# Half of the first group's second layer moved ahead of the last first layer, in a DLRM tower on eight cores

## The chip, the cores and the metric

The kernel runs on the 8 cores of one Trainium2 chip. Each core handles 256 of the 2048 samples and needs nothing from the others. The metric is the device time in microseconds of the slowest core; the kernel before takes 124.19 us, the median of three runs (124.02 to 124.39).

## The reference, cut to what matters

Each sample gathers 26 rows of 64 numbers from tables in memory. Rows and a dense vector become an interaction, which is normalised to 384 numbers `z`; together with the 256 dense numbers it goes through three dense layers. The change concerns those alone:

```python
z = _L0_rec_ref(r_dense_t, e, ..., 384)             # (2048, 384 that are not masked)
h = jnp.concatenate([z, r_dense_t], axis=1)
h = jnp.maximum(h @ W_top1 + b_top1, 0.0)           # layer 1, 512 wide
h = jnp.maximum(h @ W_top2 + b_top2, 0.0)           # layer 2, 256 wide
y = h @ W_top3                                      # layer 3, 1 wide
```

All numbers are 32-bit floats.

## The kernel before

Every engine has its instruction list written out by hand, in one block per engine; they meet through semaphores alone. What stands in a list is done in that order.

The 256 samples of a core come in five blocks of 64, 64, 64, 32 and 32 samples. Blocks 0 and 1 form group 0 (128 samples), blocks 2, 3 and 4 form group 1 (128 samples). GpSimd gathers the rows piece by piece; from those, unit by unit, the other engines make the interaction; a block is then normalised, transposed by TensorE (`transpose_z`) and scaled into `zT`. ScalarE does the scaling for blocks 0, 1, 2 and 4 (`copy_zT`, line 818, three instructions each), VectorE for block 3 (`scale_zT`, line 1118).

The three layers run per group on TensorE. The dense share of layer 1 lies ready in `hpart` and is put into PSUM first (`seed_first`, `seed_last`). Then:

- `layer1(g, m)`, line 522: three products of 128x128 weights by 128 samples for the m-th quarter of the 512 outputs. Each product of this size is two TensorE records in the trace, so `layer1(1, 0)` and `layer1(1, 1)` are 12 records. `layer1(1, 0)` waits for all `zT` of group 1. The results of m = 0, 1 go to the bank `p_c[0]`, of m = 2, 3 to `p_z[0]`.
- `layer2_first(m)`, line 532: the m-th half of layer 2 of group 0, four products (8 records) into the bank `p_m`. Its input `h1` comes from `relu1_first` on VectorE (line 1124).
- `layer2_last(m, half)`, line 546: layer 2 of group 1, in halves of two products (4 records), into `p_z[1]` (m = 0) and `p_c[1]` (m = 1). `half` 0 needs `relu1_low` (ScalarE, line 831), `half` 1 needs `relu1_high` (VectorE, line 1129).
- `layer3(g)`, line 563: two products (4 records) with weights of one column. `layer3(0)` needs `relu2_first` (VectorE, line 1136, two instructions, both halves of `h2` of group 0) and writes into `p_m`; `layer3(1)` needs `relu2_low` (ScalarE, line 836) for its first product and `relu2_high` (VectorE, line 1141) for its second.
- `copy_y(g)`, ScalarE, line 841, brings the outputs of group g to SBUF. After both, SyncE writes the 256 outputs to memory with one DMA (line 332).

The end of the three lists before, after group 1's last transpose:

- TensorE (lines 727 to 739): `layer2_first(0)`, `transpose_z(4)`, `layer1(1, 0)`, `(1, 1)`, `(1, 2)`, `layer2_last(0, 0)`, `layer1(1, 3)`, `layer2_last(1, 0)`, `layer2_first(1)`, `layer2_last(0, 1)`, `layer2_last(1, 1)`, `layer3(0)`, `layer3(1)`.
- ScalarE: `copy_zT(4)`, `relu1_low`, `relu2_low`, `copy_y(0)`, `copy_y(1)`.
- VectorE: `relu1_first`, `out_stats(4)`, `scale_zT(3)`, `relu1_high`, `relu2_first`, `relu2_high`.

Of the kernel before, what the change touches and what calls it, by code (L numbers as in the profile page):

```python
# [70 lines left out]
def group_samples(g):  # L71
    return BLOCK_FROM[GROUPS[g][0]], sum(BLOCK_SIZES[n] for n in GROUPS[g])
# [37 lines left out]
def build(nc, A, out):  # L110
    with ExitStack() as ctx:
# [6 lines left out]

        ids_sb = sb("ids_sb", [P, 2, STREAMS * TILES], I32)
        packs = {n: sb(n, [P, sum(w for _, w in cols)]) for n, cols in PACKS.items()}  # L120
        view = {}
        for n, cols in PACKS.items():
# [178 lines left out]
        def h1_at(g, m):  # L301
            size = group_samples(g)[1]
            at = m * size if g == 0 else m % 2 * size
            return h1_bank[g][m // 2][:, at:at + size]

        def h2_at(g, m):
            size = group_samples(g)[1]
            at = m * size if g == 0 else 0
            return h2_bank[g][m][:, at:at + size]
# [52 lines left out]
        def _(pe):  # L362
# [108 lines left out]
            def transpose_z(n):  # L471

                pe.wait_ge(s_zn, n + 1)
                size = BLOCK_SIZES[n]
                if size == 64:
                    pe.transpose(out_bank[n][:, 0:P], z[n][:, 0:P], ident)
                    last = pe.transpose(out_bank[n][:, P:P + size], z[n][0:size, P:2 * P], ident[0:size, 0:size])
                else:
                    last = pe.transpose(out_bank[n][:, 0:ZL * size], z[n][0:ZL * size, :],
                                        ident[0:ZL * size, 0:ZL * size])  # L480
                last.then_inc(s_zT_in, 1)
# [34 lines left out]
            def layer1(g, m):  # L516
                if m == 0:
                    pe.wait_ge(s_zT, (2, 4)[g])
                    if g == LAST:
                        pe.wait_ge(s_zTv, 1)  # L520
                for j in range(ZL):
                    last = pe.matmul(h1_at(g, m), w1[:, j, m * P:(m + 1) * P], zT[g][:, j, :], start=False,  # L522
                                     stop=(j == ZL - 1), skip_group_check=True)
                if m == 3 or g == LAST and m == 1:
                    last.then_inc(s_h1_in[g], 1)

            def layer2_first(m):
                if m == 0:
                    pe.wait_ge(s_h1, 1)
                    pe.wait_ge(s_top, 16)  # L530
                for j in range(H1 // P):
                    last = pe.matmul(h2_at(0, m), w2[:, j, m * P:(m + 1) * P],  # L532
                                     h1[0][:, j, :], start=(j == 0), stop=(j == H1 // P - 1), skip_group_check=True)
                if m == 1:
                    last.then_inc(s_h2_in[0], 1)

            def layer2_last(m, half):
                if m == 0 and half == 0:
                    pe.wait_ge(s_h1_low, 1)
                    pe.wait_ge(s_zst, 2 * UNITS)  # L540
                if m == 1 and half == 0:
                    pe.wait_ge(s_t, 2 * UNITS)
                if m == 0 and half == 1:
                    pe.wait_ge(s_h1_high, 1)
                for j in (2 * half, 2 * half + 1):
                    last = pe.matmul(h2_at(LAST, m), w2[:, j, m * P:(m + 1) * P],
                                     h1[LAST][:, j, :], start=(j == 0), stop=(j == H1 // P - 1), skip_group_check=True)
                if half == 1:
                    last.then_inc(s_h2_in[LAST], 1)
# [7 lines left out]
            def layer3(g):  # L557
                size = group_samples(g)[1]
                pe.wait_ge((s_h2, s_h2_low)[g], 1)
                for j in range(H2 // P):  # L560
                    if g == LAST and j == 1:
                        pe.wait_ge(s_h2_high, 1)
                    last = pe.matmul(h2_bank[g][0][0:1, 0:size], w3[:, j:j + 1], h2[g][:, j, :], start=(j == 0),
                                     stop=(j == H2 // P - 1))
                last.then_inc(s_y_in[g], 1)
# [160 lines left out]
            transpose_z(3)  # L726
            layer2_first(0)
            transpose_z(4)
            layer1(1, 0)
            layer1(1, 1)  # L730
            layer1(1, 2)
            layer2_last(0, 0)
            layer1(1, 3)
            layer2_last(1, 0)
            layer2_first(1)
            layer2_last(0, 1)
            layer2_last(1, 1)
            layer3(0)
            layer3(1)
        @blk.scalar  # L740
        def _(act):
# [71 lines left out]
            def copy_zT(n):  # L813
                g = next(g for g, blocks in enumerate(GROUPS) if n in blocks)
                size, at = BLOCK_SIZES[n], BLOCK_FROM[n] - group_samples(g)[0]
                act.wait_ge(s_zT_in, n + 1)
                for j, run in enumerate(RUNS[size]):
                    last = act.activation(zT[g][:, run, at:at + size], out_bank[n][:, j * size:(j + 1) * size],
                                          ACT.Identity, scale=gbl[:, 0, run:run + 1], bias=gbl[:, 1, run:run + 1])
                last.then_inc(s_zT, 1)  # L820
# [8 lines left out]
            def relu1_low():  # L829
                act.wait_ge(s_h1_in[LAST], 1)  # L830
                act.activation(h1[LAST][:, 0:2].rearrange("p m s -> p (m s)"),
                               h1_bank[LAST][0][:, 0:2 * group_samples(LAST)[1]], ACT.Relu).then_inc(s_h1_low, 1)

            def relu2_low():
                act.wait_ge(s_h2_in[LAST], 1)
                act.activation(h2[LAST][:, 0, :], h2_at(LAST, 0), ACT.Relu, bias=b2[:, 0:1]).then_inc(s_h2_low, 1)

            def copy_y(g):
                first, size = group_samples(g)
                act.wait_ge(s_y_in[g], 1)  # L840
                act.activation(y[0:1, first:first + size], h2_bank[g][0][0:1, 0:size], ACT.Copy).then_inc(s_y, 1)
# [188 lines left out]
            norm_out(4)  # L1030
            copy_zT(4)
            relu1_low()
            relu2_low()
            copy_y(0)
            copy_y(1)
        @blk.vector
        def _(dve):
# [67 lines left out]
            def out_stats(n):  # L1105

                dve.wait_ge(s_o_in, n + 1)
                link(dve.bn_stats(lst[n][:], out_bank[n][:, 0:block_shape(n)[3]]))
                dve.memset(carrier[:, BLOCKS + n:BLOCKS + n + 1], 0.0)
                link(dve.bn_aggr(lmv[n][:], lst[n][:]))  # L1110
                dve.scalar_tensor_tensor(out=lsq[n][:], in0=lmv[n][:, 0:1], scalar=lmv[n][:, 0:1],
                                         in1=lmv[n][:, 1:2], op0=ALU.mult, op1=ALU.add).then_inc(s_lsq, 1)

            def scale_zT(n):
                size, at = BLOCK_SIZES[n], BLOCK_FROM[n] - group_samples(LAST)[0]
                dve.wait_ge(s_zT_in, n + 1)
                for j, run in enumerate(RUNS[size]):
                    last = dve.tensor_scalar(zT[LAST][:, run, at:at + size], out_bank[n][:, j * size:(j + 1) * size],
                                             gbl[:, 0, run:run + 1], gbl[:, 1, run:run + 1], ALU.mult, ALU.add)
                last.then_inc(s_zTv, 1)  # L1120
# [6 lines left out]
            def relu1_high():  # L1127
                dve.wait_ge(s_h1_in[LAST], 2)
                dve.tensor_scalar(h1[LAST][:, 2:4].rearrange("p m s -> p (m s)"),
                                  h1_bank[LAST][1][:, 0:2 * group_samples(LAST)[1]], 0.0, None,  # L1130
                                  ALU.max).then_inc(s_h1_high, 1)

            def relu2_first():
                dve.wait_ge(s_h2_in[0], 1)
                for m in (0, 1):
                    last = dve.tensor_scalar(h2[0][:, m, :], h2_at(0, m), b2[:, m:m + 1], 0.0, ALU.add, ALU.max)
                last.then_inc(s_h2, 1)

            def relu2_high():
                dve.wait_ge(s_h2_in[LAST], 2)  # L1140
                dve.tensor_scalar(h2[LAST][:, 1, :], h2_at(LAST, 1), b2[:, 1:2], 0.0, ALU.add,
                                  ALU.max).then_inc(s_h2_high, 1)
# [172 lines left out]
            relu1_first()  # L1315
            out_stats(4)
            scale_zT(3)
            relu1_high()
            relu2_first()
            relu2_high()  # L1320

# [82 lines left out]
```

## Time and profile before

| | before |
|---|---|
| median of 3 runs | 124.19 us (124.02 to 124.39) |
| profiled execution, its own time | 123.77 us |
| span of that execution, slowest core | 121.9 us |
| spans of the eight cores | 120.8 to 121.9 us |
| mean granted TensorE clock of a core | 0.972 to 0.986 |
| PE, DVE, ACT, POOL busy | 79%, 55%, 47%, 64% |

PE is TensorE's matmul row, DVE VectorE, ACT ScalarE, POOL GpSimd. The span is the time from the first to the last instruction of a core in the profiled execution, and 1.87 us of the device time lie around it. The end of a matmul is modelled by the profile, and consecutive matmuls overlap: a start-to-start distance says more than a duration. The granted clock is a share of TensorE's full clock: 1.00 is 2.4 GHz, 0.50 is 1.2 GHz.

### The profile page before, as it was taken

What the parts mean: (1) busy time and instruction counts of PE and PEld (TensorE: products, weight loads), DVE (VectorE), ACT (ScalarE), POOL (GpSimd) and SP (SyncE); (2) the same over time, 40 slices, a digit from 0 to 9 for tenths busy, and PEclk for the clock granted to TensorE, in tenths of its full rate; (3) what the DMA queues carried; (4) which work ended last, traced back from release to release, by engine and by line L of the source; (5) the groups of instructions that cost most, each with busy time, mean ns of one, the idle gap of its engine ahead of it and who ended that gap; (6) DMA issues with size and microseconds to landing.
All of it is one profiled execution on the core that took longest, in us unless ns stands there. A gap on an engine that the chain in (4) does not pass through costs nothing.

```text
span 121.9 us, 2461 instructions; the slowest of 8 cores (120.8 to 121.9 us)
## 1 busy us (share of the span) xinstructions
PE 96.6 (79%) x891; PEld 66.3 (54%) x891; DVE 66.7 (55%) x171; ACT 57.6 (47%) x171; POOL 78.3 (64%) x107
## 2 busy tenths in 40 slices
PE   0037167999746997988996699989799999998793
PEld 0026014353532875774545575657496785886792
DVE  0489795761851266166328808828539765564031
ACT  3100231116295865663627637279366667356302
POOL 4177889888889888889888898888890000000000
PEclk9999999999996579999999999999999999999999
DMA  2951291110860611110111011111010000000000
GB/s 68 183 167 22 85 359 46 22 22 11 249 231 18 198 26 22 22 20 18 22 22 20 13 27 22 22 22 26 12 22 11 8 0 0 8 0 5 0 0 0
DMA packets 2974, 6.22 MB, mean 51 GB/s; under 512 B 1233, under 2 KB 1490, under 8 KB 2706
## 3 DMA queue, kind: packets, MB, share of 16 engines
q1 hardware_dynamic: 866, 3.60, 8.9%
q0 software_dynamic: 1664, 1.71, 7.5%
q10 hardware_dynamic: 432, 0.76, 2.2%
q8 instruction: 7, 0.11, 0.4%
q14 instruction: 5, 0.04, 0.1%
HBM read 6.06 MB, written 0.00 MB: 50 GB/s over the span
## 4 chain that ended last, share of the span: by engine, by line
POOL 57%; PE 23%; issue 9%; DMA 6%; DVE 2%; ACT 1%; POOLq 0%
POOL rows L349 38%; POOL spacer L356 19%; DMA rows<-table_in,idx 3%; DMA ids_sb<-ids_in 3%; PE p_z L422 2%; PE p_rt L459 2%; PE p_u L395 2%; PE p_c L410 2%; PE p_m L532 1%; PE p_c L522 1%; PE p_m L522 1%; PE p_z L522 1%; PE p_rt L445 1%; PE p_q L459 1%; PE p_u L459 1%
## 5 line engine op out<-in xcount | busy, mean ns | idle before, releaser
L349 POOL DMA_INDIRECT rows<-table_in,idx x52 | 51.0, 980 | 12.7 <-issue 9.0
L356 POOL MEMSET spacer<- 128x512 f32 x48 | 26.1, 544 | 0.1
L410 PE MATMUL p_c<-usb,wcg 128*128 128x512 f32 (+1 forms) x36 | 19.1, 625 | 2.4 <-ACT usb L760 2.4
L1072 DVE TENSOR_REDUCE cvar<-csq 128x16 f32<-128x512 f32 (+1 forms) x18 | 11.2, 625 | 15.0 <-ACT csq L775 14.7
L395 PE MATMUL p_u<-mix,rows_n 128*128 128x192 f32 (+4 forms) x66 | 11.1, 309 | 4.0 <-DVE rows_n L1063 2.6
L760 ACT ACTIVATE usb<-p_u 64x512 f32<-64x512 f32 (+1 forms) x18 | 9.8, 544 | 8.2 <-PE p_u L395 7.9
L775 ACT ACTIVATE csq<-p_c 128x512 f32<-128x512 f32 (+1 forms) x18 | 9.8, 547 | 7.8 <-PE p_c L410 7.6
L395 PEld LDWEIGHTS p_u<-mix,rows_n 128*128 128x128 f32 x66 | 9.7, 190 | 6.7 <-DVE rows_n L1063 5.3
L1080 DVE TENSOR_TENSOR tx<-p_c,crstd 128x512 f32<-128x512 f32 (+1 forms) x18 | 11.2, 625 | 3.0 <-ACT crstd L783 1.7
L422 PEld LDWEIGHTS p_z<-tx 128*64 128x64 f32 x256 | 10.1, 142 | 3.1 <-issue 1.0
L422 PE MATMUL p_z<-tx 128*64 128x68 f32 x256 | 11.6, 233 | 0.0
L379 PEld LDWEIGHTS p_q<-gram,rowsT 128*128 128x128 f32 x52 | 8.1, 225 | 5.6 <-ACT rowsT L747 5.3
L379 PE MATMUL p_q<-gram,rowsT 128*128 128x128 f32 x52 | 9.9, 328 | 1.3 <-ACT rowsT L747 1.3
L410 PEld LDWEIGHTS p_c<-usb,wcg 128*128 128x128 f32 x36 | 6.0, 203 | 6.3 <-ACT usb L760 3.1
L1052 DVE TENSOR_TENSOR prod<-p_q,rows 128x384 f32<-128x384 f32 (+3 forms) x11 | 5.2, 471 | 6.8 <-PE p_q L379 6.6
L790 ACT ACTIVATE zst<-p_z 128x256 f32<-128x256 f32 (+1 forms) x18 | 6.4, 357 | 4.3 <-PE p_z L422 4.3
L753 ACT ACTIVATE rrstd<-rvar_e 128x6 f32<-128x6 f32 (+3 forms) x11 | 2.2, 204 | 12.3 <-DVE rvar_e L1057 10.4
L369 PEld LDWEIGHTS p_rt<-rows_pack,rows 128*128 128x128 f32 x26 | 3.6, 162 | 5.9 <-DMA rows<-table_in,idx 3.7
L369 PE MATMUL p_rt<-rows_pack,rows 128*128 128x128 f32 x26 | 5.8, 322 | 1.0 <-DMA rows<-table_in,idx 1.0
L595 PE MATMUL p_m<-rows_pack,wc 128*128 128x128 f32 x1 | 0.4, 448 | 7.6 <-DVE wc L1175 7.6
L1063 DVE TENSOR_TENSOR rows_n<-rows,rrstd 128x384 f32<-128x384 f32 (+3 forms) x11 | 5.2, 471 | 1.6 <-ACT rrstd L753 1.0
L588 PE MATMUL p_m<-wl,fold_w 128*64 128x512 f32 x10 | 6.0, 706 | 0.0
(162 smaller groups left out, 152.5 us busy)
## 6 DMA issues: line engine op xcount, KB each, us to landing
wl<-wl_in SPq DMA_DIRECT2D x1, 1280.0 KB
w<-w_in SPq DMA_DIRECT2D x1, 1280.0 KB
rows<-table_in,idx POOLq DMA_INDIRECT x52
w<-w_in SPq DMA_DIRECT2D x1, 512.0 KB
dense_pack<-dense_pack_in SPq DMA_DIRECT2D x1, 384.0 KB
rows_pack<-rows_pack_in ACTq DMA_DIRECT2D x1, 256.0 KB, 3.5
mix_pack<-mix_pack_in ACTq DMA_DIRECT2D x1, 247.0 KB
small_pack<-small_pack_in ACTq DMA_DIRECT2D x1, 238.5 KB
```

Of the source, the lines that this page charges most:

```text
L349: pool.indirect_dma_start(rows[:, t, h, :], None, A["table"], bass.IndirectOffsetOnAxis(ap=idx[:, n:n + 1], axis=0),).then_inc(s_landed[c] ...
L356: pool.memset(spacer[:], 0.0).then_inc(s_space, 1)
L369: last = pe.transpose(p_rt[:, n * P:(n + 1) * P], rows[:, lo + n, :, :].rearrange("p a d -> p (a d)"), ident)
L379: last = pe.matmul(p_q[:, n * P:(n + 1) * P], rowsT[:, n * P:(n + 1) * P], gram[:].rearrange("p a d -> p (a d)"), start=True, stop=True)
L395: last = pe.matmul(p_u[:, (a - FROM[k]) * PROJ:(b + 1 - FROM[k]) * PROJ], rows_n[:, t, :, :].rearrange("p a d -> p (a d)"), mix[:, t % PER ...
L410: pe.matmul(p_c[h][:, 0:w], wcg[:], usb[h][:, 0:w], start=True, stop=True).then_inc(s_c_in, 1)
L422: last = pe.matmul(p_z[h][half:half + 2 * PROJ, at:at + 2 * TW], pair[:, 0:2 * PROJ], pair, start=True, stop=True)
L760: act.activation(usb[h][0:D, 0:w], p_u[D * h:D * h + D, 0:w], ACT.Copy).then_inc(s_u, 1)
L775: act.activation(csq[h][:, 0:size], p_c[h][:, 0:size * PROJ].rearrange("p (a b) -> p a b", b=PROJ), ACT.Square, scale=float(PROJ) ** -0.5) ...
L790: act.activation(zst[:, lo:lo + size // GS, :, 0:PROJ], src[:, :, 0:2 * PROJ].rearrange("p g (a w) -> p g a w", a=2), ACT.Copy)
L1072: dve.tensor_reduce(cvar[h][:, 0:size], csq[h][:, 0:size], AX.X, ALU.add).then_inc(s_cvar, 1)
L1080: dve.tensor_tensor(tx[k % 2][:, half * h:half * h + half, 0:2 * PROJ].rearrange("p n (a w) -> p n a w", a=2), p_c[h][:, 0:size * PROJ].re ...
```

## The change

Three lists are reordered; no instruction is added, removed or altered. On TensorE, `layer2_first(1)` moves from behind `layer2_last(1, 0)` to behind `transpose_z(4)`, and `layer3(0)` takes the place it left. On ScalarE `copy_y(0)` moves ahead of `relu2_low`; on VectorE `relu2_first` moves ahead of `relu1_high`.

```diff
@@ -726,16 +726,16 @@
             transpose_z(3)
             layer2_first(0)
             transpose_z(4)
+            layer2_first(1)
             layer1(1, 0)
             layer1(1, 1)
             layer1(1, 2)
             layer2_last(0, 0)
             layer1(1, 3)
             layer2_last(1, 0)
-            layer2_first(1)
+            layer3(0)
             layer2_last(0, 1)
             layer2_last(1, 1)
-            layer3(0)
             layer3(1)
         @blk.scalar
         def _(act):
@@ -1030,8 +1030,8 @@
             norm_out(4)
             copy_zT(4)
             relu1_low()
+            copy_y(0)
             relu2_low()
-            copy_y(0)
             copy_y(1)
         @blk.vector
         def _(dve):
@@ -1315,8 +1315,8 @@
             relu1_first()
             out_stats(4)
             scale_zT(3)
+            relu2_first()
             relu1_high()
-            relu2_first()
             relu2_high()
```

## Rows read from the trace of the kernel before

**Rows 1.** The page: its head, the granted clock in 40 slices, the chain.
```profile
span 121.9 us, 2461 instructions; the slowest of 8 cores (120.8 to 121.9 us)
...
PEclk9999999999996579999999999999999999999999
...
POOL 57%; PE 23%; issue 9%; DMA 6%; DVE 2%; ACT 1%; POOLq 0%
```

**Rows 2.** The chain in order of time, 100 to 122 us: start, us, what.
```profile
112.34 0.10 PE p_u L479
112.44 0.03 issue
112.47 0.92 ACT zT L818 x3
...
117.34 0.89 PE p_m L532 x8
...
119.66 0.45 PE p_z L563 x4
```

**Rows 3.** Waits, 112 to 122 us: waiting instruction, releaser, total, times, longest.
```profile
DVE h L1129 <- PE p_z L522: 4.7, 1, 4.7
...
PE p_c L522 <- ACT zT L818: 1.0, 1, 1.0
```

**Rows 4.** Timeline of core 2 around the gap: start, duration, engine, line, operation.
```profile
111.26 1.08 PE L532 MATMUL p_m<-h,w 128*128 128x128 f32 x8
...
112.18 0.25 PE L479 MATMUL p_u<-rows_pack,z 96*128 96x96 f32 x1
112.47 0.92 ACT L818 ACTIVATE zT<-p_u,small_pack 128x32 f32<-128x32 f32 x3 [0.42 <-PE p_u L479]
...
113.44 1.60 PE L522 MATMUL p_c<-zT,w 128*128 128x128 f32 x12 [1.01 <-ACT zT L818]
...
115.08 0.38 ACT L831 ACTIVATE h<-p_c 128x256 f32<-128x256 f32 x1 [1.70 <-PE p_c L522]
...
115.55 0.68 PE L546 MATMUL p_z<-h,w 128*128 128x128 f32 x4
```

**Rows 5.** The same timeline, the last layers.
```profile
116.06 0.83 PE L522 MATMUL p_z<-zT,w 128*128 128x128 f32 x6
...
116.73 0.61 PE L546 MATMUL p_c<-h,w 128*128 128x128 f32 x4
116.93 0.42 DVE L1129 TENSOR_SCALAR h<-p_z 128x256 f32<-128x256 f32 x1 [4.72 <-PE p_z L522]
...
117.18 1.06 PE L532 MATMUL p_m<-h,w 128*128 128x128 f32 x8
...
118.07 0.61 PE L546 MATMUL p_z<-h,w 128*128 128x128 f32 x4
118.28 0.61 DVE L1136 TENSOR_SCALAR h<-p_m,small_pack 128x128 f32<-128x128 f32 x2 [0.92 <-PE p_m L532]
...
118.52 0.61 PE L546 MATMUL p_c<-h,w 128*128 128x128 f32 x4
118.72 0.37 ACT L836 ACTIVATE h<-p_z,small_pack 128x128 f32<-128x128 f32 x1 [3.26 <-PE p_z L546]
...
119.06 0.60 PE L563 MATMUL p_m<-h,small_pack 128*1 128x128 f32 x4
119.17 0.35 DVE L1141 TENSOR_SCALAR h<-p_c,small_pack 128x128 f32<-128x128 f32 x1 [0.28 <-PE p_c L546]
...
119.49 0.60 PE L563 MATMUL p_z<-h,small_pack 128*1 128x128 f32 x4
119.69 0.27 ACT L841 ACTIVATE y<-p_m 1x128 f32<-1x128 f32 x1 [0.61 <-PE p_m L563]
120.13 0.27 ACT L841 ACTIVATE y<-p_z 1x128 f32<-1x128 f32 x1 [0.17 <-PE p_z L563]
```

**Rows 6.** Stretches: window, length, busy us (count) of PE, PEld, DVE, ACT, POOL, PEclk, DMA.
```profile
112.40:113.45 1.05, 0.04 (x2) 0.02 (x1) 0.00 (x0) 0.92 (x3) 0.00 (x0) 1.00 0.00 0
```

**Rows 7.** Line 379, 41 to 44 us, the clock at half: duration min/median/max in ns.
```profile
L379 PE MATMUL p_q<-gram,rowsT x6: 421/421/584, 41.5 to 42.7; 128*128 128x128 f32 x6
```

**Rows 8.** Timeline of TensorE, 48 to 100 us: a wait that no semaphore explains.
```profile
69.69 1.36 PE L395 MATMUL p_u<-mix,rows_n 128*128 128x160 f32 x8 [1.16 <-issue]
```

## The prediction, made before the changed kernel was run

> **What bounds the kernel now.** I read the page from the top down and looked for the stretch the change lives in. The chain of the page is mostly GpSimd, which issues the gathers (57%), with 23% on TensorE [rows 1]. But the gathers are over long before the end, and every moved instruction runs in the last ten microseconds. So the share of 57% says nothing about this change; the chain in order of time does. There the last stretch is TensorE from instruction to instruction, with one exception: from 112.47 to 113.39 us the chain is not TensorE but the three ScalarE instructions that scale the last block into `zT` [rows 2]. The list of waits says the same from TensorE's side: the only wait of its matmul row in this stretch is 1.0 us, `layer1(1, 0)` for `zT` [rows 3]. In the stretch around it TensorE's matmul row is busy 0.04 of 1.05 us while the granted clock is 1.00, which is 2.4 GHz [rows 6]. The same list shows that VectorE idles 4.7 us in one piece before `relu1_high` [rows 3]. That is the shape of the case: a hole of one microsecond on the engine that sets the end, and behind it work that does not depend on what the hole waits for.
>
> **The measure that I use.** A record of this size ends 0.275 us after its start by the profile, but records follow each other much closer. The eight of `layer2_first(1)` start at 117.18 and the next group at 118.07: 0.89 us for eight, 0.111 each. The four of `layer3(0)` start at 119.06 and those of `layer3(1)` at 119.49: 0.43 us for four [rows 5]. These distances are what a group costs on TensorE's path.
>
> A second quantity is needed, the time from the end of a releasing instruction to the moment from which matmuls run at their pace. Three rows give it. `zT` ends at 113.39 and the first matmul starts at 113.44, but twelve records take 1.60 where eleven distances and a last record make 1.50, so the pace begins at about 113.54, which is 0.15 later. `relu1_low` ends at 115.46, the matmul starts at 115.55 and four records take 0.68 instead of 0.61: pace from 115.62, 0.16 later [rows 4]. `relu2_first` ends at 118.89 (118.28 and 0.61) and `layer3(0)` starts at 119.06 with the ordinary 0.60 for four: 0.17 later [rows 5]. I take 0.16.
>
> **Part 1: `layer2_first(1)` goes into the hole.** Its inputs are there: `h1` of group 0 and the weights were used by `layer2_first(0)` from 111.26 on [rows 4]. `transpose_z(4)` starts at 112.18; the eight records follow one distance behind it, from 112.29. The last then starts at 113.07 and ends at 113.34. `zT` is ready at 113.39 and pace begins at 113.54 in any case. A next record could have started at 113.18, so there is 0.36 us of slack up to 113.54. In the hole the group costs nothing; the cover is the scaling by ScalarE (0.92 us), and were that gone the group would cost its full 0.89 there and the move would bring nothing. ScalarE reads another bank (`p_u`) than TensorE writes now (`p_m`). What this costs ScalarE the trace doesn't show; the nearest row is `relu1_low`, 256 columns wide, which took 0.38 us at 115.08 with TensorE at work, against 0.31 (0.92 by three) for each of the `zT` instructions of 32 columns with TensorE idle [rows 4]. Put all of the difference down to TensorE and none to the width, and three instructions grow by 0.21 together; that is the upper end. I take zero, since the width explains the difference as well, and nothing below zero, since no instruction of ScalarE gets less to do. At the old place the move takes away 0.89.
>
> **Part 2: `layer3(0)` takes that place.** It costs 0.43 there, so `layer2_last(0, 1)` starts 0.89 - 0.43 = 0.46 earlier, at 117.61 instead of 118.07, if nothing else is late. What could be late is its own input: `relu1_high` ends at 117.35 (116.93 and 0.42), and with 0.16 that is 117.51 [rows 5]. It is 0.10 earlier than needed. Without `layer3(0)` there this wait would have ended last, so of the 0.43 only 0.33 are a real price. Where does its new input come from? `relu2_first` can start when `layer2_first(1)` ends, at about 113.38, and needs 0.61, so it ends at 113.99. Queued behind it on VectorE is `relu1_high`, which waits until 116.93: nearly 3 us of slack. Behind `layer3(0)` on TensorE stand `layer2_last(0, 1)` and everything after; its wait for `relu2_first` has the same 3 us to spare.
>
> **Part 3: `copy_y(0)` ahead of `relu2_low` on ScalarE.** Now it stands in front of an instruction on the path. `layer3(0)` starts at 117.18 and ends 0.60 later, at 117.78; the copy (0.27) runs from 117.82 to 118.09. `relu2_low` can start only when `layer2_last(0, 1)` is done, 117.61 + 0.61 + 0.04 = 118.26. So the copy is out of the way by 0.17. If it weren't, `relu2_low` has more room: its successor's second half waits for `relu2_high`, which comes later still. Cost zero. The rule that speaks against such moves is in the Trainium skill, TensorE: Matmul & The Clock Gate, Part 1, "Architectural detail", says that ScalarE and VectorE take their instructions strictly first in, first out, so a waiting instruction holds all behind it. By that rule both moved instructions could hold a relu; by the rows above the sum stays the same, since both finish before the one behind them can start.
>
> **Part 4: the end.** `layer2_last(1, 1)` moves from 118.52 to 118.06 and ends at 118.67. `relu2_high` (0.35) follows 0.04 later, as before, from 118.71 to 119.06. Before, nobody waited for it: TensorE was still busy with `layer3(0)`, and that group itself had started 0.10 later than the pace allows (119.06, where 118.52 + 0.44 = 118.96) since `relu2_first` ended only at 118.89 [rows 5]. Both go, 0.53 in all. In their place comes a new wait: `layer3(1)` does its first product early (`relu2_low` is done at 118.63) and then waits for `relu2_high`: 119.06 + 0.16 = 119.22 for the third record, 119.33 for the last, end at 119.60. `copy_y(1)` starts at 119.64 instead of 120.13. **The gain is 0.49 us.** So of the 0.89 us that leave the path, 0.43 come back with `layer3(0)`; at the end 0.53 leave and a new idle time of 0.50 enters, which nets 0.03. What follows, the copy of 0.27, one DMA of the same size and its wait, is unchanged, since SyncE waits for both copies and the second is the later one in both orders.
>
> Against the profiled execution: span 121.9 - 0.5 = 121.4, own time 123.77 - 0.49 = 123.28. That execution lies 0.42 below the median of the runs; the difference carries over, so the median is 124.19 - 0.49 = 123.70, or 0.39% less.
>
> **Bounds.** The delay after `relu2_high` decides. With the smallest start of the rows, 0.05 (`zT` to the first matmul), the gain is 0.60; with 0.17 and the extra 0.10 of a slow first record on top, it is 0.38. With the 0.21 on ScalarE's scaling as well it is 0.17. So 0.17 to 0.60 for the mechanism as described.
>
> On the price of a group the Trainium skill, TensorE: Matmul & The Clock Gate, "Back-to-back issue gap", gives about 81 ns for each pair of weight load and matmul at 128 columns. An estimate by it makes `layer3(0)` cost four times 0.081 = 0.32 and the gain 0.59, as `relu1_high` then ends last; the rows of this very line show 0.43.
>
> **The rivals.**
>
> *A, more: the waits on VectorE cost TensorE less than I take.* If `layer3(1)` went on 0.05 after `relu2_high`, its third record would start at 119.11, the last end at 119.49 and the copy start at 119.53: a gain of 0.60, 123.6 us. For it: the matmul behind `zT` was started after 0.05 [rows 4]. Against it: the wait that is most like this one, `layer3(0)` for a relu of VectorE with weights of one column, took 0.17 [rows 5].
>
> *B, little: the hole isn't as free as it looks.* The group would have to push `layer1(1, 0)`. Its slack is 0.36; the eight records would have to take 1.25 us rather than 0.89, or ScalarE would have to be held up by as much. The price is what exceeds it: an excess of 0.3 leaves a gain of 0.2, 124.0 us. At the half clock one such record lasts 421 ns against 275 [rows 7], and eight would do this; but the granted clock is 1.00 across the hole [rows 6], and the drops of the page lie in slices 13 to 15 only, around 40 us [rows 1].
>
> *C, slower: a stall of the issue in the last stretch.* One matmul group waited 1.16 us at 68.5 us for nothing that a semaphore explains, only "issue" [rows 8]. The order of the list around the end changes, and TensorE reaches its last instructions up to 0.9 us sooner than before. If the next instructions are not there by then, TensorE stands still. One stall of that size on the path gives -0.49 + 1.16 = +0.67, 124.9 us; it decides from a stall of 0.49 on. For it: such stalls exist. Against it: the last stretch shows none, and the count of instructions ahead of each place hardly changes.
>
> *D, it doesn't do what it says:* if `layer2_first(1)` had to wait for something in the new place, it would be for its own weights or `h1`, and both are proven by `layer2_first(0)` just before. I give it no more than 2 in 100; the time would be 124.2.
>
> **How the numbers follow.** Forecast 0.75, A 0.07, B 0.10, D 0.02, C 0.06. Predicted is the forecast's time, 123.70. A difference of about 0.3% (0.37 us) is what a measurement of this kernel can tell from none. The forecast lies only 0.12 beyond it, and the runs before scatter by 0.17 below and 0.20 above their median, so I count three quarters to four fifths of the forecast's chance as faster: 0.59, with A 0.66. The rest of it (0.16), B and D make 0.28 for within 0.3%. C makes 0.06 for slower. The range: from a gain of 0.60 and a run 0.15 below, 123.45, to 124.15, which takes in the worst bound (124.02), most of B and the scatter. It leaves out C, D and the tails.
>
> **What would show it.** In the changed kernel: eight records of line 532 directly behind the last transpose, and line 522 still starting 0.05 after the end of the last `zT`, with TensorE's idle time before it down from 1.0 to about 0.1 us (part 1). Line 1136 starts about 1 us after that transpose ends, some 3 us ahead of line 1129 (part 2). From the start of line 522 to the start of `layer2_last(0, 1)` 4.17 us instead of 4.63 (part 2). The `y` copy of group 0 finished before line 836 starts (part 3). A wait of `layer3(1)` for line 1141, and from line 522's start to the last copy's start 6.20 instead of 6.69 us (part 4). Wrong would be: a start of line 522 later than 0.1 after `zT`, an idle time in front of `layer2_last(0, 1)`, or an "issue" wait behind 112 us. And the sum would be right and the result still unclear if the gathers, which set when the last stretch begins and differ by 1.1 us between cores [rows 1], came out differently.

## The result, and the profile after the change

The changed kernel takes 123.30 us (median of 22 runs, 122.47 to 123.93) against 123.81 for the kernel before (22 runs, 123.15 to 124.39). The ratio is 0.9965 with a 95% interval of 0.9949 to 0.9981: 0.35% faster, or 0.43 us (0.24 to 0.63). The direction and the size of the gain are near the forecast (0.39%). Whether the gain passes the 0.3% that the prediction named as its line stays open, since the interval reaches from 0.19% to 0.51%. The time itself lies below the stated range, which began at 123.45. In some of the comparisons below, up to three executions of the kernel before fell into a slower state with a lower granted clock on one die; the ratios leave them out, the medians beside them don't. The profiled execution of the changed kernel took 123.46 us, with a span of 121.7.

The last stretch as the timeline of the changed kernel (core 7, the slowest) shows it, start and duration first:

```profile
112.15 0.25 PE L479 MATMUL p_u<-rows_pack,z 96*128 96x96 f32 x1
...
112.24 1.08 PE L532 MATMUL p_m<-h,w 128*128 128x128 f32 x8
112.44 0.92 ACT L818 ACTIVATE zT<-p_u,small_pack 128x32 f32<-128x32 f32 x3 [0.41 <-PE p_u L479]
113.36 0.61 DVE L1136 TENSOR_SCALAR h<-p_m,small_pack 128x128 f32<-128x128 f32 x2 [1.17 <-PE p_m L532]
...
113.41 1.60 PE L522 MATMUL p_c<-zT,w 128*128 128x128 f32 x12
...
116.59 0.53 PEld L546 LDWEIGHTS p_c<-h,w 128*128 128x128 f32 x4
116.70 0.61 PE L546 MATMUL p_c<-h,w 128*128 128x128 f32 x4
116.91 0.43 DVE L1129 TENSOR_SCALAR h<-p_z 128x256 f32<-128x256 f32 x1 [2.94 <-PE p_z L522]
117.24 0.30 PEld L563 LDWEIGHTS p_m<-h,small_pack 128*1 128x1 f32 x4
117.24 0.60 PE L563 MATMUL p_m<-h,small_pack 128*1 128x128 f32 x4
117.77 0.52 PEld L546 LDWEIGHTS p_z<-h,w 128*128 128x128 f32 x4 [0.22 <-issue]
117.77 0.71 PE L546 MATMUL p_z<-h,w 128*128 128x128 f32 x4
117.88 0.27 ACT L841 ACTIVATE y<-p_m 1x128 f32<-1x128 f32 x1 [2.44 <-PE p_m L563]
...
118.32 0.61 PE L546 MATMUL p_c<-h,w 128*128 128x128 f32 x4
118.52 0.37 ACT L836 ACTIVATE h<-p_z,small_pack 128x128 f32<-128x128 f32 x1 [0.38 <-PE p_z L546]
...
118.94 0.81 PE L563 MATMUL p_z<-h,small_pack 128*1 128x128 f32 x4
118.97 0.35 DVE L1141 TENSOR_SCALAR h<-p_c,small_pack 128x128 f32<-128x128 f32 x1 [1.64 <-PE p_c L546]
119.37 0.09 PEld L563 LDWEIGHTS p_z<-h,small_pack 128*1 128x1 f32 x2 [0.35 <-DVE h L1141]
119.79 0.27 ACT L841 ACTIVATE y<-p_z 1x128 f32<-1x128 f32 x1 [0.90 <-PE p_z L563]
```

Against [rows 4]: the eight records of line 532 now lie in the hole, and line 522 starts 0.05 us behind the end of `zT` (113.36), as it did before. The hole of 1.0 us in TensorE's row [rows 3] has shrunk to 0.09 (113.32 to 113.41, with the modelled end of the last record).

The gathers set when the last stretch begins, and that differs between cores and runs. So from here on the stretch is measured from the start of line 522 to the start of the last copy of y. This distance was 6.69 or 6.70 us on all eight cores before, and is 6.38 or 6.39 on all eight after: 0.31 us less, where I had worked out 0.49. It repeats to 0.01 us from core to core, here and in every run below, and is much sharper than the device time. The main instructions, counted from the start of line 522:

| | before | predicted | after |
|---|---|---|---|
| `layer2_last(1, 0)` starts | 3.29 | 3.29 | 3.29 |
| `layer3(0)` starts | 5.62 | 3.74 | 3.83 |
| `layer2_last(0, 1)` starts | 4.63 | 4.17 | 4.36 |
| `layer2_last(1, 1)` starts | 5.08 | 4.62 | 4.91 |
| `relu2_high` ends | 6.08 | 5.62 | 5.91 |
| last copy starts | 6.69 | 6.20 | 6.38 |

Up to 3.29 all is as worked out. Between 3.29 and 4.91 the kernel loses 0.29 us against the prediction, around `layer3(0)`; 0.11 of it comes back behind `layer2_last(1, 1)`. The chain of the changed kernel, in order of time, shows the new stop at the end, the one that was forecast:

```profile
118.94 0.03 issue
118.97 0.36 DVE h L1141
119.33 0.04 issue
119.37 0.39 PE p_z L563 x2
```

### The profile page after: what moved, and what is told of

It reads as the page before. It is cut to its first block, busy times and chain, and to the rows that moved or that the text cites. A ratio compares the mean times of both kernels' runs of the same rounds, so it can differ in the third digit from the quotient of the medians.

```text
span 121.7 us, 2461 instructions; the slowest of 8 cores (120.2 to 121.7 us)
## 1 busy us (share of the span) xinstructions
PE 96.2 (79%) x891; PEld 65.3 (54%) x891; DVE 68.4 (56%) x171; ACT 57.5 (47%) x171; POOL 78.8 (65%) x107
## 4 chain that ended last, share of the span: by engine, by line
POOL 58%; PE 24%; issue 8%; DMA 6%; DVE 2%; ACT 1%; POOLq 0%
POOL rows L349 39%; POOL spacer L356 19%; DMA ids_sb<-ids_in 3%; DMA rows<-table_in,idx 3%; PE p_c L410 3%; PE p_z L422 2%; PE p_rt L459 2%; PE p_u L395 2%; PE p_m L522 2%; PE p_c L522 1%; PE p_z L522 1%; PE p_rt L445 1%; PE p_u L459 1%; PE p_q L459 1%; PE p_z L546 1%
## 5 line engine op out<-in xcount | busy, mean ns | idle before, releaser
L349 POOL DMA_INDIRECT rows<-table_in,idx x52 | 51.6, 993 | 12.5 <-issue 8.7
L410 PE MATMUL p_c<-usb,wcg 128*128 128x512 f32 (+1 forms) x36 | 18.6, 607 | 2.3 <-ACT usb L760 2.3
L379 PEld LDWEIGHTS p_q<-gram,rowsT 128*128 128x128 f32 x52 | 7.6, 213 | 5.2 <-ACT rowsT L747 4.9
L379 PE MATMUL p_q<-gram,rowsT 128*128 128x128 f32 x52 | 9.3, 312 | 1.2 <-ACT rowsT L747 1.2
```

Of the source, the lines that this page charges most:

```text
L349: pool.indirect_dma_start(rows[:, t, h, :], None, A["table"], bass.IndirectOffsetOnAxis(ap=idx[:, n:n + 1], axis=0),).then_inc(s_landed[c] ...
L379: last = pe.matmul(p_q[:, n * P:(n + 1) * P], rowsT[:, n * P:(n + 1) * P], gram[:].rearrange("p a d -> p (a d)"), start=True, stop=True)
L410: pe.matmul(p_c[h][:, 0:w], wcg[:], usb[h][:, 0:w], start=True, stop=True).then_inc(s_c_in, 1)
```

## The experiments

All of them edit the last stretch. Three were timed repeatedly; the other five are one execution each, and there only the trace is used, which has all eight cores. Each times its own stretch, from the start of line 522 to the last copy of y, unless it says otherwise.

Two theories stood first. **S, the switch:** going from weights of 128 columns to weights of one column, and back, costs TensorE about 0.1 us each way; the sign of it would be that the weight load isn't done ahead there. In the rows above the load of line 546 at 116.59 stands 0.11 ahead of its matmul; that of line 563 at 117.24 doesn't stand ahead, nor does that of line 546 at 117.77. **M:** `relu1_high` releases TensorE late, wherever `layer3(0)` stands. A third, **W**, was that a semaphore wait in front of a group costs 0.1 even when it has long been met.

**Only the half of layer 2 moved.** This undoes the move of `layer3(0)` and of its copy:

```diff
             layer2_last(1, 0)
-            layer3(0)
             layer2_last(0, 1)
             layer2_last(1, 1)
+            layer3(0)
             layer3(1)
...
-            copy_y(0)
             relu2_low()
+            copy_y(0)
             copy_y(1)
```

> Only layer2_first(1) and relu2_first are moved; layer3(0) stays in front of layer3(1), copy_y(0) behind relu2_low. All times count from the start of line 522 (the end of the hole) to the start of the last copy of y: 6.69 us before the change, 6.38 after. Theory S (a switch between weights of 128 columns and of one column costs TensorE about 0.1 us each way, so layer3(0) in the middle costs 0.7 rather than 0.43): layer2_last(0, 1) is then bound by relu1_high and starts at 3.98, the last copy at 6.14, 0.24 better than after. Rival M (the loss against the prediction comes from relu1_high, which releases TensorE late, wherever layer3(0) stands): layer2_last(0, 1) starts at 4.36 as after, the last copy at 6.4 to 6.5. In the timed runs S gives a ratio of about 0.9955 to before, M 0.998.

The timeline (core 3):

```profile
113.76 1.60 PE L522 MATMUL p_c<-zT,w 128*128 128x128 f32 x12
...
117.26 0.42 DVE L1129 TENSOR_SCALAR h<-p_z 128x256 f32<-128x256 f32 x1 [2.94 <-PE p_z L522]
...
117.74 0.71 PE L546 MATMUL p_z<-h,w 128*128 128x128 f32 x4
...
118.29 0.61 PE L546 MATMUL p_c<-h,w 128*128 128x128 f32 x4
...
118.83 0.60 PE L563 MATMUL p_m<-h,small_pack 128*1 128x128 f32 x4
...
119.90 0.27 ACT L841 ACTIVATE y<-p_z 1x128 f32<-1x128 f32 x1 [0.17 <-PE p_z L563]
```

`layer2_last(0, 1)` starts at 3.98, 0.06 after `relu1_high` ends, and the last copy at 6.14, both as S has it. M falls. The distance 118.29 to 118.83 is 0.54 again, though `relu2_first` had ended 4.5 us before (at 114.33). So moving half of layer 2 alone is worth 0.55 us in this stretch, and moving `layer3(0)` as well gives 0.24 of it back. The timed runs don't confirm it: 123.64 us (12 runs) against 124.0 (23 runs), ratio 0.9985 with an interval of 0.9952 to 1.0019, which holds both S's 0.9955 and M's 0.998. By device time this version is shown better neither than the changed kernel nor than the kernel before, and its ratio even lies nearer to 1 than the changed kernel's 0.9965; only the trace tells them apart.

**The wait of `layer3(0)` taken ahead of `layer1(1, 3)`.** In the changed kernel, so that no wait stands right in front of the group:

```diff
-                pe.wait_ge((s_h2, s_h2_low)[g], 1)
+                if g == LAST:
+                    pe.wait_ge(s_h2_low, 1)
...
+            pe.wait_ge(s_h2, 1)
             layer1(1, 3)
             layer2_last(1, 0)
             layer3(0)
```

> The changed kernel with the wait of layer3(0) for relu2_first taken ahead of layer1(1, 3), so that no wait stands right in front of layer3(0). Theory S: layer3(0) still starts 0.54 us behind layer2_last(1, 0). Rival W: 0.45, and a last copy 0.1 earlier at 6.28 from the start of line 522.

`layer2_last(1, 0)` starts at 117.01 and `layer3(0)` at 117.55 (line 564 in this kernel):

```profile
117.01 0.61 PE L546 MATMUL p_c<-h,w 128*128 128x128 f32 x4
...
117.55 0.60 PE L564 MATMUL p_m<-h,small_pack 128*1 128x128 f32 x4
```

The distance is still 0.54 us, and the last copy comes 6.39 (120.10 - 113.71) after the start of line 522: W falls for this wait.

**`layer3(0)` on 128 columns of weights.** Group 0's output is computed with a piece of `w2` in place of `w3`, so this kernel leaves out the true output of group 0:

```diff
-                    last = pe.matmul(h2_bank[g][0][0:1, 0:size], w3[:, j:j + 1], h2[g][:, j, :], start=(j == 0),
+                    rows_out, weights = (P, w2[:, j, 0:P]) if g == 0 else (1, w3[:, j:j + 1])
+                    last = pe.matmul(h2_bank[g][0][0:rows_out, 0:size], weights, h2[g][:, j, :], start=(j == 0),
                                      stop=(j == H2 // P - 1))
```

> The changed kernel with layer3(0) on 128 columns of weights (a piece of w2 in place of w3), so that the output of group 0 is not the reference's; all else in its place. Theory S: no switch, so layer3(0) starts 0.45 us behind layer2_last(1, 0) instead of 0.54, and layer2_last(0, 1) 0.44 behind that with four records in 0.61 instead of 0.53 and 0.71; last copy at 6.1 from the start of line 522 instead of 6.38. Rival W (a semaphore wait in front of a group costs 0.1 even where it is long met): 0.54 and 6.38 as now.

The timeline (core 0; `layer3` is line 564 here):

```profile
116.99 0.61 PE L546 MATMUL p_c<-h,w 128*128 128x128 f32 x4
...
117.33 0.53 PEld L564 LDWEIGHTS p_m<-h,w 128*128 128x128 f32 x4
117.44 0.61 PE L564 MATMUL p_m<-h,w 128*128 128x128 f32 x4
117.78 0.53 PEld L546 LDWEIGHTS p_z<-h,w 128*128 128x128 f32 x4
117.89 0.61 PE L546 MATMUL p_z<-h,w 128*128 128x128 f32 x4
...
118.33 0.61 PE L546 MATMUL p_c<-h,w 128*128 128x128 f32 x4
```

The loads stand 0.11 ahead again, the distances are 0.45, 0.45 and 0.44, and the slow first record is gone (0.61 where it was 0.71). From `layer2_last(1, 0)` to `layer2_last(1, 1)` it takes 1.34 us instead of 1.62. The last copy starts at 6.11 instead of 6.38. With more columns of weights the stretch is 0.27 us shorter: S holds in each of its numbers. Every wait stands where it stood in the changed kernel, so W falls for the wait in front of `layer2_last(0, 1)` too.

**The same on 32 columns of weights.** As above, with `(32, w2[:, j, 0:32])`.

> The changed kernel with layer3(0) on 32 columns of weights (a piece of w2), so that the output of group 0 is not the reference's. With 128 columns the switch was free: 0.45 us from layer2_last(1, 0) to layer3(0), last copy at 6.11 from the start of line 522. Theory S1 (any weights narrower than the array break the loading ahead): 0.54, and 6.38. Theory S2 (it is the single column): 0.45, and 6.11.

```profile
116.84 0.61 PE L546 MATMUL p_c<-h,w 128*128 128x128 f32 x4
...
117.38 0.36 PEld L564 LDWEIGHTS p_m<-h,w 128*32 128x32 f32 x4
117.38 0.62 PE L564 MATMUL p_m<-h,w 128*32 128x128 f32 x4
117.93 0.52 PEld L546 LDWEIGHTS p_z<-h,w 128*128 128x128 f32 x4 [0.20 <-issue]
117.94 0.71 PE L546 MATMUL p_z<-h,w 128*128 128x128 f32 x4
```

0.54 in front, 0.56 behind and 0.71 for the first group after it; the last copy at 6.41. So it isn't the single column. Since this run and the one on 128 columns take their weights from the same place of the same tensor, it is the width and not the operand. (The width of the weights is also the number of output rows; these runs can't part the two.) The price with a width between 32 and 128 columns was not measured; the last section shows what the weight loads do at 64.

**`layer3(0)` issued twice in its new place.** The first of the two signals nothing.

```diff
             layer2_last(1, 0)
+            layer3(0, quiet=True)
             layer3(0)
```

> The changed kernel with layer3(0) issued twice in its new place; the second gives the same numbers and signals. Theory S (a fixed price at the switch, an ordinary price per record): the second four records start 0.44 us behind the first, and the last copy of y comes 0.44 later, 6.82 from the start of line 522 instead of 6.38. Rival N (records with one column of weights cost more each, wherever they stand): the second group costs as much as the first does, some 0.63, and the last copy comes at about 7.0.

```profile
117.51 1.03 PE L563 MATMUL p_m<-h,small_pack 128*1 128x128 f32 x8
...
118.48 0.71 PE L546 MATMUL p_z<-h,w 128*128 128x128 f32 x4
```

Eight records take 0.97 to the next group where four take 0.53, so the second four cost 0.44, and the last copy comes at 6.82. The price stands at the two ends, not on the records: N, by which every one-column record costs more, falls.

**VectorE's order put back** (`relu1_high` ahead of `relu2_first`), all else as changed:

```diff
-            relu2_first()
             relu1_high()
+            relu2_first()
             relu2_high()
```

> The changed kernel with VectorE's order put back: relu1_high ahead of relu2_first. If a waiting instruction holds all behind it, relu2_first runs only from 3.97 to 4.58 us after the start of line 522, layer3(0) starts at 4.6 to 4.75 instead of 3.83, and everything behind it on TensorE moves with it: last copy at 7.15 to 7.25 instead of 6.38, slower than before the change (6.69), ratio 1.004. If relu2_first could pass the waiting relu1_high, nothing would change: 6.38, ratio 0.9965.

```profile
117.01 0.42 DVE L1129 TENSOR_SCALAR h<-p_z 128x256 f32<-128x256 f32 x1 [4.72 <-PE p_z L522]
117.36 0.60 DVE L1136 TENSOR_SCALAR h<-p_m,small_pack 128x128 f32<-128x128 f32 x2
...
118.01 0.60 PE L563 MATMUL p_m<-h,small_pack 128*1 128x128 f32 x4 [0.58 <-DVE h L1136]
```

The last copy comes at 7.03 (120.55 - 113.52) instead of 6.38, and the kernel becomes slower than before the change: 124.37 us (10 runs) against 123.89 (13 runs), ratio 1.0046, interval 1.0015 to 1.0077. `relu2_first` has had its input since 113.43 (the eight records of line 532 start at 112.35 and take 1.08), and for 3.6 us it stands behind `relu1_high`, which waits; TensorE stands behind both. The expected 7.15 to 7.25 was too late: `relu2_first` starts at 3.84, not at 3.97, as it begins even 0.07 before `relu1_high` ends, and line 563 starts 0.05 after the relu's end, not up to 0.17. The Trainium skill, TensorE: Matmul & The Clock Gate, Part 1, "Architectural detail", has VectorE take its instructions strictly in order; this run agrees, with 0.65 us.

**The hole filled twice:** `layer2_first(1)` is issued twice behind the last transpose.

```diff
             transpose_z(4)
+            layer2_first(1, quiet=True)
             layer2_first(1)
             layer1(1, 0)
```

> The changed kernel with layer2_first(1) issued twice in the hole, sixteen records. Theory of the hole (it is 1.25 us long from the first record to the pace of line 522, and the moved group uses 0.89 of it): the first 0.36 of the second group are free, the rest pushes the end. From the start of the last transpose of line 479 to the last copy of y 8.12 us, against 7.64 in the changed kernel. Rival F (the moved group fills the hole, as the idle rest cannot be used): 8.5.

```profile
112.84 0.25 PE L479 MATMUL p_u<-rows_pack,z 96*128 96x96 f32 x1
...
112.92 1.97 PE L532 MATMUL p_m<-h,w 128*128 128x128 f32 x16
...
114.74 1.50 PE L522 MATMUL p_c<-zT,w 128*128 128x128 f32 x12
...
121.02 0.27 ACT L842 ACTIVATE y<-p_z 1x128 f32<-1x128 f32 x1 [0.90 <-PE p_z L563]
```

From the transpose to the last copy it is 8.18 us against 7.64: 0.89 us more work costs 0.54, so 0.35 of it was free. (The expected 8.12 is a slip of 0.05 in adding: its own terms, 7.64 and 0.53, make 8.17.) The slack of 0.36 that part 1 named is real, and the hole holds more than the eight moved records. Line 522's twelve records now take 1.50, not 1.60, since TensorE doesn't stop in front of them.

**A better order.** All of group 1's layer 1 ahead of its layer 2, and `layer3(0)` beside `layer3(1)`, so that the width changes once:

```diff
             layer2_first(1)
             layer1(1, 0)
             layer1(1, 1)
             layer1(1, 2)
-            layer2_last(0, 0)
             layer1(1, 3)
+            layer2_last(0, 0)
             layer2_last(1, 0)
-            layer3(0)
             layer2_last(0, 1)
             layer2_last(1, 1)
+            layer3(0)
             layer3(1)
...
-            copy_y(0)
             relu2_low()
+            copy_y(0)
             copy_y(1)
```

> The last layers in the order of their inputs: layer2_first(1), layer1(1, 0 to 3), layer2_last(0, 0), (1, 0), (0, 1), (1, 1), layer3(0), layer3(1). The four products of layer2_last that need only relu1_low then cover relu1_high. By theory S: from the start of line 522 to the last copy of y 5.74 us, against 6.38 after the change and 6.69 before; 0.95 us better than before, a ratio of about 0.992. By rival M (relu1_high releases TensorE 0.4 late): layer2_last(0, 1) starts at 3.85 rather than 3.68, and the last copy at about 5.9.

```profile
113.09 1.60 PE L522 MATMUL p_c<-zT,w 128*128 128x128 f32 x12
...
116.76 0.61 PE L546 MATMUL p_z<-h,w 128*128 128x128 f32 x4
...
118.82 0.27 ACT L841 ACTIVATE y<-p_z 1x128 f32<-1x128 f32 x1 [0.17 <-PE p_z L563]
```

The last copy starts at 5.73, as forecast to 0.01, and `layer2_last(0, 1)` at 3.67, with neither a stop nor a slow record in front of it. The runs give 122.83 us (12 runs) against 124.0 (23 runs), ratio 0.9926, interval 0.9892 to 0.9959: this version is faster than the kernel before. Its stretch is 0.65 shorter than the changed kernel's: 0.24 is what the first experiment gained by putting `layer3(0)` back, and the other 0.41 is `layer2_last(0, 1)` no longer waiting for `relu1_high` (it starts 0.31 earlier than in that experiment, at 3.67 instead of 3.98, and its first record isn't slow, 0.61 instead of 0.71). The two versions weren't timed side by side, and the intervals of their ratios to before overlap, so device time doesn't show that this one beats the changed kernel.

## Why the prediction was right, and where it was wrong

**The level, which put the time outside the range.** The step is "the difference carries over, so the median is 124.19 - 0.49". It took the median of three runs as the kernel's level and their spread of 0.17 and 0.20 as its scatter. Over 22 runs the same kernel has a median of 123.81 and runs from 123.15 to 124.39; the three are among these and lay in their upper half. Whether that was chance or a slower spell stays open. Of the 0.40 between forecast (123.70) and result (123.30), 0.38 are this, and the rest of 0.02 is the gain in device time (0.51 between the medians, 0.49 forecast). On the level of the 22 runs the same forecast would have been 123.32; the measured ratio, 0.9965, put on the old level gives 123.76, inside the range. A range for an absolute time has to hold the doubt about the level as well as that about the change, and mine held too little of the first.

**Part 1 was right,** point by point: the group fits into the hole (it starts 0.09 behind the transpose, 0.11 expected) and costs 0.89 (1.97 for sixteen records, 1.08 for eight), ScalarE's scaling doesn't take longer (0.92 before and after), line 522 is not pushed, and the slack is 0.35 where 0.36 was named. Rival B falls with it.

**Part 2 failed in its price.** The step is "it costs 0.43 there". In that place `layer3(0)` costs 0.73: 1.62 from `layer2_last(1, 0)` to `layer2_last(1, 1)`, less 0.89 for the other two groups. The 0.43 was the distance between two groups of one column each, a pair of neighbours between which no switch is paid. So `layer2_last(0, 1)` started 0.27 earlier than before (4.36 against 4.63), not 0.46. The price of the switch stood in [rows 5] all the same: 118.52 to 119.06 is 0.54, where four records take 0.44. I saw the 0.10 and put it down to `relu2_first`, which ended at 118.89 and so seemed to be the reason. It was a coincidence of two times: in the changed kernel and in five of the runs above (all but the two with wider weights and the one with VectorE's order put back) the same 0.54 stands with the input long there. `relu1_high`, the other suspect, had ended at 117.34, 0.43 before `layer2_last(0, 1)` started.

**Part 3 was right:** the copy of group 0 ran 117.88 to 118.15, and line 836 started at 118.52, when its input came.

**Part 4 had the right wait and a wrong size.** `layer3(1)` waits for line 1141, as the chain shows. The step that failed is "119.06 + 0.16": `relu2_high` ends at 119.32, the third record starts at 119.37, so the delay is 0.05, and the last copy follows `relu2_high` by 0.47 instead of 0.58. The 0.16 holds for weights of 128 columns, whose first record after a wait is slow by 0.07 to 0.10 (1.60 for twelve, 0.68 for four), and two of its three rows were of that kind; the third, the 0.17 that I had taken as the row most like it, contained the switch. Rival A's mechanism was thus the true one here, hidden by the miss in part 2. Together: 0.49 forecast, 0.29 lost at the switches, 0.11 won back, 0.31 measured.

**The other rivals.** C, a stall of the issue: the changed kernel shows an "issue" of 0.22 in front of the weight load of line 546, which by the prediction's own list is a sign of being wrong. It is the switch and not a stall of rival C's kind, as it goes when the weights are 128 wide. No stall of a microsecond appears. D falls, since the moved group starts 0.09 behind the transpose and waits for nothing. The slow side exists in another form than I had: a list in which `relu2_first` stays behind `relu1_high` ends 0.65 later and is slower than before, which is why the change moves VectorE's instruction too.

**The estimate by the Trainium skill** (TensorE: Matmul & The Clock Gate, "Back-to-back issue gap", 81 ns for each pair at 128 columns, which the prediction set for each record of these 32-bit products): the rows show 0.11 us for a record inside a group, so the sum by that figure (a gain of 0.59) came out further from 0.31 than the sum by rows (0.49).

The device time gained 0.43 (0.24 to 0.63), which holds both the 0.31 of the traces and the 0.49 of the forecast. That the forecast of the ratio looks so close (0.9961 against 0.9965) is therefore partly chance.

## What to carry to other kernels

When a group of matmuls is moved, price it by its new neighbours: here a group of four records with one column of weights between groups with 128 cost 0.28 us more than the same group on 128 columns, and with 32 columns 0.30 more. Keep products of one width together, or give the narrow one full width where its extra output rows do no harm. And when an instruction starts just after an input arrives, look for a second place with the same gap and the input long there, before the gap is put down to the input.

## What the runs showed of the hardware that I had not expected

- **A change of the weights' width costs TensorE about 0.1 us into the narrow group** (0.54 instead of 0.45), **and 0.1 out of it** (0.52 to 0.56 instead of 0.44), plus a slow first record behind it (0.71 instead of 0.61 for four). It was nearly the same for one column and for 32, and absent for 128. In these places the weight load starts with its matmul instead of 0.11 ahead. The Trainium skill, TensorE: Matmul & The Clock Gate, Part 2, step 1, says that the queue pulls weight loads ahead of matmuls in flight when the row groups don't conflict or the load goes to the background buffer; the traces agree inside groups and between groups of one width. Why the load isn't ahead at a change of width is open: the rows show that it is so, not the cause.
- **The loads behave the same way at 64 columns.** The trace of the kernel before had this all along, in its middle. Line 459 and line 422 have weights of 64 columns here, line 410, in front and behind, has 128:

```profile
61.11 0.20 PEld L459 LDWEIGHTS p_m<-wl,zs 128*64 128x64 f32 x4 [0.76 <-issue]
61.12 0.65 PE L459 MATMUL p_m<-wl,zs 128*64 128x256 f32 x4
...
61.38 0.71 PEld L422 LDWEIGHTS p_z<-tx 128*64 128x64 f32 x16
61.60 0.64 PE L422 MATMUL p_z<-tx 128*64 128x68 f32 x16
...
62.60 0.30 PEld L410 LDWEIGHTS p_c<-usb,wcg 128*128 128x128 f32 x2 [0.39 <-issue]
62.60 1.13 PE L410 MATMUL p_c<-usb,wcg 128*128 128x512 f32 x2
```

  From 128 columns to 64 the load starts with its matmul, from 64 to 64 it stands 0.22 ahead, from 64 to 128 it starts with its matmul again. From 48 us to the end this core has 41 places at which the next group has another width (1, 32, 64 or 128 columns, 128 rows): at 39 the load is at most 0.003 us ahead, at two 0.03. At all 11 places with 64 columns on both sides it is 0.06 to 0.22 ahead. What a switch to 64 costs in time is not shown by this, and a load can also lack its lead after a wait for an input.
- **The pace of one-column records is that of 128-column records** (0.11 us), though their weights load in 0.08 instead of 0.19 us.
- **After a wait, matmuls with one-column weights resume in 0.05 us** at their full pace; those with 128 columns start 0.05 to 0.09 after the releaser's end, with a first record 0.07 to 0.10 longer.
- **Left open:** the price at 64 columns, and `w3`'s column with 127 unused columns beside it, which would keep y as it is and avoid the switch, were not tried; in the better order above the latter could save at most the one switch that is left, some 0.1 us.
